# Self-attention heads by full 64x128 products, read out of TensorE's banks in quarters

**Profiler page.** How to read it: one execution, slowest core, us unless ns; L and a number is a source line. 1 busy time by engine, 2 the same in 40 slices (tenths; PEclk the granted TensorE clock), 3 DMA queues, 4 the chain that set the end, 5 groups by cost and what they waited for, 6 DMA issues and landing times.

```text
span 907.5 us, 16211 instructions
## 1 busy us (share of the span) xinstructions
PE 886.6 (98%) x6106; PEld 829.8 (91%) x6106; DVE 518.1 (57%) x1044; ACT 433.5 (48%) x975; POOL 126.3 (14%) x51
## 2 busy tenths in 40 slices
PE   6999999999999999999999999999999999989988
PEld 5899999999999999999999999999999999879888
DVE  7645555555555655565555555555555554588885
ACT  5544544445444544454445444544444444645542
POOL 6600031001300040004000400040000001263000
PEclk9999999999999999999999999999999999999999
DMA  7200020002000100010000100020002201050000
GB/s 246 73 1 1 1 73 1 1 1 74 0 0 0 72 0 0 0 48 24 0 0 0 72 0 0 0 72 0 0 0 75 65 1 47 1 174 1 1 2 24
DMA packets 14193, 26.18 MB, mean 29 GB/s; under 512 B 2760, under 2 KB 12240, under 8 KB 13136
## 3 DMA queue, kind: packets, MB, share of 16 engines
q1 hardware_dynamic: 11504, 25.18, 8.1%
q10 hardware_dynamic: 2656, 0.53, 0.3%
HBM read 25.18 MB, written 0.52 MB: 28 GB/s over the span
## 4 chain that ended last, share of the span: by engine, by line
PE 93%; DVE 4%; ACT 1%; issue 1%; DMA 1%; SPq 0%; DVEq 0%
PE ps L1042 31%; PE ps L1135 21%; PE ps L1137 11%; PE ps L1027 10%; PE ps L962 7%; PE ps L1033 3%; PE ps L1057 3%; PE ps L1017 2%; PE ps L1050 2%; PE ps L1334 1%; PE ps L1259 1%; DMA WKs<-in_L_xattn_WK_dram 1%; DVE fp L811 1%; DVE xn L655 1%; PE ps L1156 0%
## 5 line engine op out<-in xcount | busy, mean ns | idle before, releaser
L1042 PE MATMUL ps<-ctxT,qp 128*128 128x400 f32 (+1 forms) x1536 | 333.9, 358 | 0.2
L1135 PE MATMUL ps<-ctxs,probsT 128*128 (+2 forms) x832 | 309.5, 409 | 0.0
L1042 PEld LDWEIGHTS ps<-ctxT,qp 128*128 128x128 f32 x1536 | 264.1, 189 | 4.9 <-DVE ctxT L697 1.9
L1137 PE MATMUL ps<-ctxs,probsT 128*128 (+2 forms) x832 | 231.9, 279 | 0.0
L704 DVE TENSOR_TENSOR probsT<-ps,probsT 128x512 fp32r<-128x512 f32 (+1 forms) x256 | 150.2, 588 | 126.5 <-ACT probsT L457 125.4
L1135 PEld LDWEIGHTS ps<-ctxs,probsT 128*128 128x128 f32 (+1 forms) x832 | 156.6, 188 | 29.3
L457 ACT ACTIVATE probsT<-ps 128x512 fp32r<-128x512 f32 (+1 forms) x256 | 131.9, 516 | 87.4 <-PE ps L1027 86.5
L1137 PEld LDWEIGHTS ps<-ctxs,probsT 128*128 128x128 f32 (+1 forms) x832 | 157.3, 189 | 0.0
L1027 PE MATMUL ps<-ident,probs 128*128 128x128 f32 (+1 forms) x832 | 132.8, 273 | 2.6 <-issue 1.6
L1027 PEld LDWEIGHTS ps<-ident,probs 128*128 128x128 f32 (+1 forms) x832 | 102.1, 140 | 12.4 <-issue 2.2
L467 ACT ACTIVATE probs<-ps,negmax 128x1200 f32<-128x1200 f32 x64 | 80.8, 1262 | 61.2 <-DVE negmax L725 61.2
(11 more groups left out here) (101 smaller groups left out, 894.6 us busy)
## 6 DMA issues: line engine op xcount, KB each, us to landing
raw<-in_ctx_dram SPq DMA_DIRECT2D x8, 1536.0 KB
WKs<-in_L_xattn_WK_dram SPq DMA_DIRECT2D x4, 256.0 KB, 5.6
WQs<-in_L_xattn_WQ_dram SPq DMA_DIRECT2D x4, 256.0 KB, 6.5
WVs<-in_L_xattn_WV_dram SPq DMA_DIRECT2D x1, 1024.0 KB, 12.1
nat<-in_L_attn_q_w_dram SPq DMA_DIRECT2D x1, 1024.0 KB, 5.6
nat<-in_L_attn_k_w_dram SPq DMA_DIRECT2D x1, 1024.0 KB, 8.1
nat<-in_L_attn_v_w_dram SPq DMA_DIRECT2D x1, 1024.0 KB, 10.4
WOs<-in_L_xattn_WO_dram SPq DMA_DIRECT2D x1, 1024.0 KB, 5.3
```

Source lines behind the costliest of these rows:

```text
L1042: ins = pe.matmul(ps[:, SC + n, 0:w], qp[:, a, k, :], ctxT[:, c, k, n * CW:n * CW + w], start=(r == 0), stop=(r == len(order) - 1))
L1135: pe.matmul(ps[:, ACC, :], probsT[0:r, 0, j, :], ctxs[0:r, b % 2, j, :, :].rearrange("p a d -> p (a d)"), start=(j == 0), stop=False)
L1137: ins = pe.matmul(ps[:, ACC, 0:D], probsT[0:r, 1, j, :], ctxs[0:r, b % 2, j, 0, :], start=False, stop=(j == NJ - 1))
```

**Starting point.**

| what | value |
|---|---|
| median of 3 runs | 909.71 us (908.46 to 910.11) |
| the profiled execution's own time | 909.71 us |
| its span in the profile | 907.5 us |
| PE (TensorE matmul) busy | 886.6 us, 98% |
| DVE (VectorE) busy | 518.1 us, 57% |
| ACT (ScalarE) busy | 433.5 us, 48% |
| `self_heads` on PE, L1272 | 256 records, first start 852.2 us, last 868.8 us |
| mean granted TensorE clock | 0.998 |

**Task.**

```python
def _L0_attn_ref(x, q_w, q_b, k_w, k_b, v_w, v_b, l_w, l_b):
    q = jnp.einsum('bsd,hpd->bhsp', x, q_w) + q_b
    k = jnp.einsum('bsd,hpd->bhsp', x, k_w) + k_b
    v = jnp.einsum('bsd,hpd->bhsp', x, v_w) + v_b
    scores = jnp.einsum('bhqp,bhkp->bhqk', q, k) / jnp.sqrt(jnp.float32(P))
    attn = jax.nn.softmax(scores, axis=2)
    ctx = jnp.einsum('bhqk,bhkp->bqhp', attn, v)
    concat = ctx.reshape(ctx.shape[0], ctx.shape[1], H * P)
    return concat @ l_w.T + l_b

x = x + _L0_xattn_ref(_layernorm(x, axis=-1), ctx_1024, ctx_1024, ...)
x = x + _L0_attn_ref(_layernorm(x, axis=-1), ...)
x = x + _L0_ffn_ref(_layernorm(x, axis=-1), ...)
```

**Patch.** For each head pair `t` and batch `e`, one matmul takes all 128 columns of `v2` for the pair and both heads of `att`: two matmuls with 128x128 outputs in place of four with 64x64 outputs. Half of each output (the blocks where one head's values meet the other head's weights) is not used. A tile now fills four banks, not two, and the useful blocks lie on the diagonal: partitions 0 to 63 in columns 0 to 63 of each 128, partitions 64 to 127 in columns 64 to 127. So each bank is read out by two instructions of 64x256 on ScalarE and two on VectorE. The order of the waits on TensorE is changed to suit the banks.

```diff
-        HEAD_BANKS = [(2, 3), (6, 7), (6, 7), (2, 3)]
+        HEAD_BANKS = [(2, 3, 0, 1), (4, 5, 6, 7), (0, 1, 6, 7), (2, 3, 4, 5)]
+        HEAD_ORDER = (0, 2, 1, 3)
...
-        def heads2_dest(i, e, part):
-
-            return heads2[:, part, :, (2 * i + e) * SQ:(2 * i + e + 1) * SQ]
-
-        def heads2_bank(i, e):
-            return ps[:, HEAD_BANKS[i][e], :].rearrange("p (t n) -> p t n", n=SQ)
+        def heads2_piece(i, c, half, part):
+
+            b, t0, lo = 2 * i + c // 2, (c % 2) * 4, half * DH
+            return (heads2[lo:lo + DH, part, t0:t0 + 4, b * SQ:(b + 1) * SQ],
+                    ps[lo:lo + DH, HEAD_BANKS[i][c], :].rearrange("p (t n) -> p t n", n=P)[:, :, lo:lo + DH])
...
             def heads2_hi(i):
-                for e in range(2):
-                    act.wait_ge(c_filled, 2 * i + e + 1)
-                    act.activation(heads2_dest(i, e, 0), heads2_bank(i, e), ACT.Copy).then_inc(c_hi, 1)
+                for n, c in enumerate(HEAD_ORDER):
+                    act.wait_ge(c_filled, 4 * i + n + 1)
+                    for half in range(2):
+                        dst, src = heads2_piece(i, c, half, 0)
+                        ins = act.activation(dst, src, ACT.Copy)
+                    ins.then_inc(c_hi, 1)
...
             def heads2_lo(i):
-                for e in range(2):
-                    dve.wait_ge(c_hi, 2 * i + e + 1)
-                    dve.tensor_tensor(heads2_dest(i, e, 1), heads2_bank(i, e), heads2_dest(i, e, 0).bitcast(F32),
-                                      ALU.subtract).then_inc(c_ready, 1)
+                for n, c in enumerate(HEAD_ORDER):
+                    dve.wait_ge(c_hi, 4 * i + n + 1)
+                    for half in range(2):
+                        dst, src = heads2_piece(i, c, half, 1)
+                        ins = dve.tensor_tensor(dst, src, heads2_piece(i, c, half, 0)[0].bitcast(F32), ALU.subtract)
+                    ins.then_inc(c_ready, 1)
...
                 for t in range(NT):
-                    for e, a in ((0, 0), (1, 1), (0, 1), (1, 0)):
-                        lo, d0 = e * SQ, a * DH
-                        ins = pe.matmul(ps[d0:d0 + DH, HEAD_BANKS[i][e], t * SQ:(t + 1) * SQ],
-                                        v2[lo:lo + SQ, i, t * P + d0:t * P + d0 + DH],
-                                        att[lo:lo + SQ, i % 2, 2 * t + a, :], start=True, stop=True)
-                        if t == NT - 1 and a != e:
+                    for e in range(2):
+                        lo = e * SQ
+                        ins = pe.matmul(ps[:, HEAD_BANKS[i][2 * e + t // 4], (t % 4) * P:(t % 4 + 1) * P],
+                                        v2[lo:lo + SQ, i, t * P:(t + 1) * P],
+                                        att[lo:lo + SQ, i % 2, 2 * t:2 * t + 2, :].rearrange("p h q -> p (h q)"),
+                                        start=True, stop=True)
+                        if t % 4 == 3:
                             ins.then_inc(c_filled, 1)
...
             self_heads(1)
+            pe.wait_ge(c_ready, 4)
             self_scores(2)
-            pe.wait_ge(c_ready, 2)
             self_scores(3)
+            pe.wait_ge(c_ready, 8)
             project_self(0)
-            pe.wait_ge(c_ready, 4)
             project_self(1)
+            pe.wait_ge(s_shifted, 3)
             self_heads(2)
             pe.wait_ge(s_shifted, 4)
+            pe.wait_ge(x_ready, NI + 2)
             self_heads(3)
-            pe.wait_ge(c_ready, 6)
+            pe.wait_ge(c_ready, 12)
             project_self(2)
             transpose_xn(2, 0)
             transpose_xn(2, 1)
-            pe.wait_ge(c_ready, 8)
+            pe.wait_ge(c_ready, 16)
             project_self(3)
```

More of the change, by code:

```diff
@@ L860, in soft_shift @@
                 if i >= 2:
-                    dve.wait_ge(c_filled, 2 * (i - 1))
+                    dve.wait_ge(c_filled, 4 * (i - 1))
                 dve.tensor_tensor(att[:, i % 2, :, :], sc, colmax[:, i % 2, :].unsqueeze(2).broadcast_to([P, 2 * NT, SQ]),
```

**After the run.** The edit cost 0.99% of the run time.

The changed kernel takes 917.97 us (median of 4 runs, 916.78 to 920.13) against 909.09 us (4 runs, 908.41 to 910.11): ratio 1.0099, 95% interval 1.0076 to 1.0124. It is slower, by 8.9 us in the medians. The profiled execution after took 918.22 us, with a span of 916.0 us against 907.5.

The account below looks back on a forecast made before the run. VectorE, not TensorE, was taken to set the pace where the change acts. Its longer splits add 2.1 us (tiles 0 and 1), 1.6 (tile 2) and about 0.5 (tile 3), together +4.2: 913.9 us, between 911.8 and 916.0.

Parts of the forecast that it names:

- VectorE sets the pace, and more work on its list moves the end: From the splits of tiles 0 and 1 to tile 2's projection, VectorE works nearly without gap; lengthening its list delays the end.
- ScalarE kept ahead of VectorE: In the readout, ScalarE's pieces grow likewise, but VectorE was expected to stay behind them; no size given.
- Half the partitions save nothing: In the readout, 64 partitions aren't cheaper: a 64x512 copy takes 694 ns, a 128x512 split 681; length per partition counts.
- A piece comes every 0.36 us: VectorE splits: a piece of 256 lasts 424 ns, less 0.06 us as in four 128x512 splits in a row, so 0.36.
- Tiles 0 and 1, forecast +2.1: Splits before tile 2's softmax: 5.8 us against 2.48, +3.3; the 0.89 gap and an earlier start leave +2.1 us.
- The earlier start that I had counted on: First split of tiles 0 and 1: can start a little earlier, as it waits for half a tile's matmuls.
- Tile 2, forecast +1.6: Split before tile 2's projection: 8 pieces at 0.36, 2.9 us against 1.28, all on the path, +1.6 us.
- Tile 3, forecast +0.5: Split before tile 3's projection: the added 1.6 us uses up its 0.9 us lead and leaves about +0.5.
- the 0.9 us that the forecast named: Tile 3's split before the change: ended at 873.25, 0.9 us ahead of the end of tile 2's projection at 874.16.

**Why the prediction was right in direction and wrong in size.**

The forecast was 913.9 us with a range of 911.8 to 916.0; 917.97 was measured. The direction, the place and the engine were right; the size, 4.2 us forecast against 8.9 measured, was not. The term that failed most is the time for a piece, 0.36 us forecast and 0.44 measured; the next is a term that the sum did not have, the half clock of TensorE.

**The main cause.** The wide matmuls leave the useful blocks on a diagonal, so VectorE and ScalarE must each read a tile in eight pieces of 64 partitions x 256, where two of 128x512 had done. On VectorE, whose work sets the end here, these splits took 14.1 us in place of 5.0. With the readout alone cut like that, and the small matmuls and the waits of before kept, the kernel took 918.4 us against 908.8. With the readout cut to 128x256, which keeps all partitions, it took 909.2. With the small matmuls put back into the changed kernel it took 916.6. So the readout is the cause, and the form of the matmuls is at most about 1 us of it.

**VectorE sets the pace, and more work on its list moves the end: right.** The softmax of tile 2 begins 0.03 us after the last split piece of tile 1, and the projections of tiles 2 and 3 both begin on a split, after waits of 1.33 and 2.63 us. ScalarE kept ahead of VectorE, as forecast: VectorE waited for it only once, before the first piece.

**Half the partitions save nothing: right.** A split of 64x256 lasted 0.422 us, where one of 128x256 lasted 0.415.

**A piece comes every 0.36 us: wrong, and the largest miss.** It rested on an overlap of neighbouring instructions, read as 0.06 us from four 128x512 splits in 2.48 us. That reading was itself off, as the 2.48 us hold the full length of the last one: the four start 0.60 us apart (854.08, 854.69, 855.28, 855.88 us) at a length of 0.68, an overlap of 0.08, which would have given 0.34. But sixteen pieces took 7.08 us, 0.44 each, with no overlap at all. It is lost when neighbours lie on different partition halves, and the changed kernel alternates at every piece. Put in the order of halves, the same pieces were 0.34 us apart, eight took 2.88 us for 3.51, and the kernel 915.0 us against 909.0 of before (0.4 us of that gain is an earlier start of VectorE). The Trainium skill, page "VectorE: DVE Perf Modes", section "Two Vector instructions with no wait between them", has a rule for this: an instruction whose input or output starts in another group of 32 partitions than the last one's in that memory starts only when every earlier one has finished. By that rule, the trace agrees: 0.44 us apart at each change of half, 0.34 without one. The size of this miss is 0.08 us x 32 pieces, 2.6 us, all on the path.

**Tiles 0 and 1, forecast +2.1, measured +3.9.** The pieces account for 16 x 0.08 = 1.3 us of the difference. The earlier start that I had counted on, some 0.3 us, did not come, and the start was 0.14 us later: VectorE began 1.97 us after the first matmul, before 1.83. Half a tile in the wide form takes TensorE nearly as long as a whole one in the small form (a tile takes 2.06 us against 1.16), and two ScalarE pieces in a row come ahead of the first VectorE piece. The Trainium skill, page "TensorEngine Tiling (Array Packing)", section "Tiling Modes", says that small tiles of the array work independently, four of them at 64x64 against two at 64x128. Here the gain of the 64x64 form is 1.8 times, by 2.06 / 1.16.

**Tile 2, forecast +1.6, measured +2.2**: eight pieces in 3.51 us against 1.28; the mis-sized step is again the 0.44.

**Tile 3, forecast +0.5, measured +1.4.** The forecast let the projection of tile 2, 4.57 us in the profile before, hide a part of the longer split. That step was sound: the split had ended 1.10 us before the projection of tile 3 began (873.25 and 874.35 us), and eight pieces at 0.36 less these 1.10 us give the 0.5; with the 0.9 us that the forecast named, it would be 0.7. In the profile after, the split takes 2.25 us more than before and starts 0.24 us later behind the start of the projection of tile 2 (2.62 us for 2.38): 2.25 + 0.24 - 1.10 = 1.39, nearly all of the 1.44. The mis-sized step is again the 0.44, 0.65 us of it. That the projection of tile 2 now took 3.14 us changed nothing here: even at 4.57 us it would have been over at 879.8, and the split ended at 881.40.

**TensorE's clock: not in the sum.** After the wait of 2.63 us the projection of tile 3 ran at a granted clock of 0.5 (1.2 GHz) and took 4.57 us, and nothing hid it; this stretch grew by 1.45 us. With twenty unused transposes in the idle time it took 3.14 us, and the kernel 917.2 us, which is within the uncertainty of the changed kernel's median. Between the medians the clock is a smaller part than in the two profiles, as it costs the kernel before something too. There the half clock fell on the projection of tile 2: from its start to that of tile 3 passed 4.76 us, and 3.85 us in the run with 128x256 pieces, where it ran at full clock. Two of the changed kernel's executions had a mean granted clock of 1.0 and took 916.8 and 917.1 us; the twelve such executions of the kernel before, in the later comparisons, took 907.9 to 909.3 us, with a median of 908.7. So with the full clock on both sides, by this estimate, about 8.3 us of the 8.9 are left.

**Together**, in the two profiles: the forecast missed 1.8 us in tiles 0 and 1, 0.6 in tile 2, 0.9 in tile 3 and 1.45 in the clock, and the rest of the span was 0.5 us shorter. That is 4.3 us on top of the 4.2, the 8.5 us between the spans.

**The moved waits: no part that shows.** No run moves them alone; this is read from the trace. TensorE now holds back the scores of tile 2 until tile 0 is split. It makes those of tiles 2 and 3 from 857.35 to 861.06 us, so those of tile 2 are done at about 859.2 (half of the way), and VectorE comes to them only at 860.88, without an idle time. The heads of tile 3 wait for `add_y` until 871.87 us and are done at 873.93, which is 1.3 us before the split of tile 2 lets the projection of tile 2 start, as forecast.

**What to carry to other kernels.**

Before a matmul is widened, count what its output costs to read. Here an instruction on 64 partitions took as long as one on 128 of the same length (0.422 and 0.415 us for 256), so cutting the readout in two by partitions doubled it, while cutting it along the length cost next to nothing (2.75 us for 2.48). Where pieces on different partition halves can't be avoided, do all of one half first, and hand over small first pieces. Where a row's duration was taken at half clock, work the sum out at full clock too, as the slow stretch can move: from a projection that VectorE's work partly hid to one that nothing hid.

**What the runs showed of the hardware that was not expected.**

- VectorE overlaps neighbours of the same partitions by about 0.08 us (starts 0.34 apart at a length of 0.42), and not across halves (0.44). With 128 partitions the starts were 0.33 apart at a length of 0.415. ScalarE behaves alike: eight pieces took 3.15 us alternating and 2.41 us by halves, that is (3.15 - 0.38) / 7 = 0.40 and (2.41 - 0.37) / 7 = 0.29 us apart.
- Half as many matmuls of 64x128 take TensorE longer than the 64x64 ones: 2.06 us against 1.16 for a tile.
- The stretch at half clock is not tied to one place. In the kernel before TensorE was busy for 1.78 us between 866 and 870, idle for 0.61 us just ahead of the projection of tile 2, and the slow stretch fell on the projection of tile 2; in the changed kernel it followed an idle 2.63 us and fell on that of tile 3; with two banks read by one instruction it followed an idle 2.31 us and fell on the scores of tiles 2 and 3. The length of the idle time alone does not tell: in that last execution TensorE idled 2.33 us ahead of the projection of tile 3 as well, and this ran at a granted clock of 1.0 in 3.13 us.
